# A two-layer decoder on one core: row-maximum shifts, value splits, softmax sums and token norms moved from VectorE to TensorE and ScalarE, a new hand-written order, and constant bf16 products in TensorE's waits

## The chip, the cores and the metric

One core of a Trainium2 chip runs the whole program. The core has five engines that matter here, each with a queue of its own that it works through strictly in order: TensorE (PE, with PEld for its weight loads), VectorE (DVE), ScalarE (ACT), GpSimd (POOL) and SyncE (SP, which issues transfers). They meet at semaphores. The metric is the device time of one execution in microseconds; the profile is of one such execution.

## The reference

The input is 32 sequences of 128 tokens with 128 features, a context of the same shape and a mask. Six steps follow one another, each wrapped as `x = layernorm(x + f(x))`:

```
x = LN(x + mamba_scan(x))              # conv, SiLU, B/C/delta, recurrence over 16 states, gate, projection
x = LN(x + windowed_cross_attn(x, ctx))  # 16 heads of 8, window of 16 keys, causal, softmax
x = LN(x + experts(x))                 # softmax gate, top 2 of 8 experts, plus a shared expert
x = LN(x + self_attn(x))               # one head, causal, softmax
x = LN(x + masked_cross_attn(x, ctx))  # softmax over 128 context rows, then a merge matrix
x = LN(x + bitlinear_ffn(x))           # 128 -> 512 -> 128 with rounded activations and ternary weights, GELU
```

All of it is fp32; a softmax is `exp(s - max(s)) / sum(exp(s - max(s)))`.

## The kernel before

The 32 sequences are worked in eight groups of four (512 tokens: a tile is 128 partitions by 512 columns). Each group passes through layers, written as generators that stop at `yield`: `front` (conv, B/C, delta), `scan` (16 states), `gates`, `keys` and `window` (windowed attention and the gate weights of the experts), `experts` (experts and self-attention) and `cross` (masked attention and the last feed-forward part). The groups are pipelined: in a full stage the scan of group g+3 runs beside the front of g+4, the window of g+2, the experts of g+1 and the cross part of g (L159 to L179). Three stages fill the pipeline, four full ones follow (the first written out, three as a loop, L169 to L173), then one without a front, and three draining stretches in which no scan is left: window, experts and cross; experts and cross; cross alone.

The order of the work on each engine is written out by hand in three tables, `FILL_SLOTS`, `SLOTS` and `DRAIN_SLOTS`: for each engine and layer, the places in the queue that its pieces take. `together` (L144) steps the generators in that order. A queue is in order, so a piece that waits holds up all pieces behind it on its engine.

What the change touches, by engine:

- VectorE. `scan_layer` (L1349) does per state the recurrence (L1365), the product `drive` (L1354) from the bank b_ps and the product `read` (L1378) from c_ps. Window attention finds the maximum of each score row (L1412) and subtracts it into SBUF (L1414), eight times a group. `shift` and `weigh` (L1311, L1318) do maximum, subtraction, sum, reciprocal and product for self- and cross-attention; L1543 is the sum of cross-attention. `front_layer` (L1331, L1334, L1337) splits B and C into three bf16 parts: it takes the first rounded part away, rounds the rest, and takes that away. L1467, L1470 and L1473 do the same for the gate weights, after a copy into comb3 (L1463). `token_norm` (L1517) applies a layer norm by token, twice a group. `start_group` (L1341) prepares the next scan.
- ScalarE. Copies out of PSUM, exponentials (window L1071, self-attention L1131, cross-attention L1148), SiLU and GELU, the decay factors of the scan (L1019), the scaling by the softmax sums in four pieces of 128 columns (L1156), and the split parts' copies (L989, L991, L1091, L1094, L1097).
- TensorE. fp32 products against weights; bf16 products with a selection matrix that spread one row of B or C over all partitions (L625, L628; they need `drive` and `read`); transposes as products with an identity. The weights `ident_b` and the constant `band_b` (L690) are bf16.
- GpSimd adds up `read` (L512) and makes head-masked keys (L521). SP loads the inputs and stores `out_tok` (L419).

## Time and profile before

| | us |
|---|---|
| median of three runs (1211.38 to 1213.33) | 1211.68 |
| the profiled execution | 1211.52 |
| its span, first to last instruction | 1209.8 |
| prologue (to the first drive product) | 0 to 43 |
| first scan stage | 43 to 124.0 |
| second and third stage | 124.0 to 236.9 to 358.1 |
| four full stages | 358.1, 492.1, 625.9, 759.0 to 892.1 |
| last scan stage | 892.1 to 1026.6 |
| draining stretches | 1026.6 to 1107, to 1158, to 1209.8 |

A stage is reckoned from one gated product (L1388) to the next; the draining stretches are cut where a group's last token norm begins. Over the span VectorE is busy 1043.8 us, TensorE 869.4, ScalarE 795.3 and GpSimd 571.7. A busy share over the span mixes stages with different limits, so the rows below are by stage. The granted clock of TensorE is given in parts of 2.4 GHz: 1.00 is that level throughout, 0.50 is the 1.2 GHz level throughout.

### The profile page before, as it was taken

What the parts mean: (1) busy time and instruction counts of PE and PEld (TensorE: products, weight loads), DVE (VectorE), ACT (ScalarE), POOL (GpSimd) and SP (SyncE); (2) the same over time, 40 slices, a digit from 0 to 9 for tenths busy, and PEclk for the clock granted to TensorE, in tenths of its full rate; (3) what the DMA queues carried; (4) which work ended last, traced back from release to release, by engine and by line L of the source; (5) the groups of instructions that cost most, each with busy time, mean ns of one, the idle gap of its engine ahead of it and who ended that gap; (6) DMA issues with size and microseconds to landing.
All of it is one profiled execution on the core that took longest, in us unless ns stands there. A gap on an engine that the chain in (4) does not pass through costs nothing. (4 is left out here: it accounts for less than half of the span.)

```text
span 1209.8 us, 15823 instructions
## 1 busy us (share of the span) xinstructions
PE 869.4 (72%) x5653; PEld 421.4 (35%) x5662; DVE 1043.8 (86%) x1505; ACT 795.3 (66%) x1165; POOL 571.7 (47%) x207
## 2 busy tenths in 40 slices
PE   6362786489748975898668974898577875987752
PEld 2120242134324432353334433443333333544331
DVE  4999898979998999899998999899998999476644
ACT  2553564387748775787758884887767674786733
POOL 4389584667454645365355636366336526200000
PEclk9575797589969996799869996899779686998975
DMA  6000000000000000000000000000000000000000
GB/s 166 1 9 0 9 10 1 9 9 2 1 0 20 1 1 0 27 12 1 1 26 11 0 0 0 26 11 0 0 18 12 1 1 9 12 1 9 12 9 9
DMA packets 29289, 13.56 MB, mean 11 GB/s; under 512 B 7512, under 2 KB 28848, under 8 KB 29232
## 3 DMA queue, kind: packets, MB, share of 16 engines
q1 hardware_dynamic: 17600, 8.77, 2.6%
q10 hardware_dynamic: 11632, 4.04, 1.3%
q8 instruction: 34, 0.56, 0.2%
q14 instruction: 23, 0.19, 0.1%
HBM read 10.71 MB, written 2.10 MB: 11 GB/s over the span
## 5 line engine op out<-in xcount | busy, mean ns | idle before, releaser
L512 POOL TENSOR_TENSOR y_sum<-y_sum,read 128x1024 f32<-128x1024 f32 x128 | 476.3, 3721 | 347.9 <-DVE read L1378 346.1
L1365 DVE TENSOR_TENSOR_SCAN state<-decay,drive 128x1024 f32<-128x1024 f32 x128 | 295.0, 2304 | 2.9 <-ACT decay L1019 1.3
L1019 ACT ACTIVATE decay<-delta,a_neg 128x1016 f32<-128x1016 f32 x128 | 144.4, 1137 | 55.5 <-DVE state L1365 43.3
L1354 DVE TENSOR_TENSOR drive<-du,b_ps 128x1024 f32<-128x1024 f32 x128 | 155.5, 1215 | 10.8 <-PE b_ps L625 8.6
L929 ACT ACT_TABLE_LOAD x118 | 151.4, 1283 | 12.4 <-issue 10.3
L1378 DVE TENSOR_TENSOR read<-state,c_ps 128x1024 f32<-128x1024 f32 x128 | 155.2, 1212 | 0.3
L521 POOL TENSOR_TENSOR k_heads<-kT,head_mask 128x1280 f32<-128x1280 f32 x32 | 82.5, 2577 | 143.3 <-PE win_ps L693 92.7
L628 PE MATMUL c_ps<-bc_split,sel 96*128 96x512 bf16 x128 | 59.4, 464 | 112.8 <-DVE read L1378 112.7
L628 PEld LDWEIGHTS c_ps<-bc_split,sel 96*128 96x128 bf16 x128 | 13.1, 102 | 172.2 <-DVE read L1378 147.1
L625 PE MATMUL b_ps<-bc_split,sel 96*128 96x512 bf16 x128 | 58.6, 458 | 18.4 <-DVE bc_split L1343 13.5
L693 PE MATMUL win_ps<-k_heads,qT 64*32 64x512 f32 x512 | 68.9, 608 | 0.0
L585 PE MATMUL last_ps<-xT,w_conv 128*128 128x512 f32 x128 | 61.0, 627 | 6.4 <-ACT xT L965 6.4
L1412 DVE TENSOR_REDUCE top<-win_ps 128x8 f32<-128x512 f32 x64 | 43.5, 680 | 14.3 <-PE win_ps L693 14.0
L800 PE MATMUL two_ps<-x,w_up 128*128 128x512 f32 x96 | 52.6, 630 | 2.1 <-DVE ak L1481 2.1
L1109 ACT ACTIVATE aq<-two_ps,up_col 128x512 f32<-128x512 f32 x56 | 38.5, 688 | 22.5 <-PE two_ps L800 20.6
L1481 DVE TENSOR_TENSOR ak<-aq,two_ps 128x512 f32<-128x512 f32 x48 | 32.6, 679 | 20.8 <-PE two_ps L805 20.8
L1071 ACT ACTIVATE probs<-probs 128x512 f32<-128x512 f32 x64 | 38.0, 626 | 14.6 <-DVE probs L1414 14.2
L1414 DVE TENSOR_TENSOR probs<-win_ps,top 128x512 f32<-128x512 f32 x64 | 44.3, 692 | 2.2
L702 PE MATMUL win_ps<-ident,probs 128*128 128x128 f32 x256 | 38.6, 292 | 8.5 <-ACT probs L1071 8.3
L684 PE MATMUL win_ps<-wt_xv,ctxT 128*64 128x128 f32 x512 | 44.1, 295 | 0.0
L802 PE MATMUL two_ps<-ak,w_down 128*128 128x512 f32 x84 | 43.8, 603 | 0.0
L1075 ACT ACTIVATE pT<-win_ps 128x512 f32<-128x512 f32 x64 | 35.8, 595 | 9.0 <-PE win_ps L702 8.9
(334 smaller groups left out, 1817.8 us busy)
## 6 DMA issues: line engine op xcount, KB each, us to landing
x_in<-in_x SPq DMA_DIRECT2D x8, 256.0 KB, 2.9
ctx_win<-in_ctx SPq DMA_DIRECT2D x8, 256.0 KB, 2.8
out_x<-out_tok SPq DMA_DIRECT2D x8, 256.0 KB, 2.2
ctx_tok<-in_ctx ACTq DMA_DIRECT2D x7, 256.0 KB, 2.9
last_tiles<-in_L_attn_conv_w SPq DMA_DIRECT2D x1, 512.0 KB, 5.0
last_tiles<-in_L_ffn_w ACTq DMA_DIRECT2D x2, 256.0 KB
w_down<-in_L_ffn_down_w ACTq DMA_DIRECT2D x1, 512.0 KB
w_up<-in_L_ffn_up_w SPq DMA_DIRECT2D x1, 512.0 KB, 6.5
```

The costliest lines, as they stand in the source:

```text
L512: pool.tensor_tensor(y_sum[:], y_sum[:], read[:, n % 2], ALU.add).then_inc(sem("y_sum"), 1)
L521: pool.tensor_tensor(k_heads[:], kT[:, b].unsqueeze(1).broadcast_to([P, PAIRS, PAD + L]), head_mask[:].unsqueeze(2).broadcast_to([P, PAIRS ...
L585: mm = pe.matmul(bank[:], w_conv[:, k, h * P:(h + 1) * P], xT[:, :, k:k + L], start=(k == 0), stop=(k == TAPS - 1))
L625: pe.matmul(b_ps[:], sel[:, n], bc_split[:], start=True, stop=True).then_inc(sem("b_ps"), 1)
L628: pe.matmul(c_ps[:], sel[:, NS + n], bc_split[:], start=True, stop=True).then_inc(sem("c_ps"), 1)
L693: mm = pe.matmul(win_ps[u][QB * c:QB * c + QB, :], qT[rows_u, b * L + QB * c:b * L + QB * c + QB], k_heads[rows_u, :, QB * c:QB * c + KW], ...
L800: pe.matmul(two_ps[1][:], w_up[:, i - 1], x2[:], start=True, stop=True).then_inc(sem("up_ps"), 1)
L929: act.preload_act_table_set(name)
L1019: act.activation(decay[:, n % 2, :, 1:], delta[:].rearrange("p h (b t) -> p (h b) t", b=NB)[:, :, 1:], ACT.Exp, scale=a_neg[:, n:n + 1]).t ...
L1354: dve.tensor_tensor(drive[:], du[:], b_ps[:].unsqueeze(1).broadcast_to(both), ALU.mult).then_inc(sem("drive"), 1)
L1365: dve.tensor_tensor_scan(state[:, n % 2].rearrange("p h t -> p (h t)"), decay[:, n % 2].rearrange("p s t -> p (s t)"), drive[:].rearrange( ...
L1378: dve.tensor_tensor(read[:, n % 2], state[:, n % 2], c_ps[:].unsqueeze(1).broadcast_to(both), ALU.mult).then_inc(sem("read"), 1)
```

## The change

The new tables give all pieces other places in the queues; of `SLOTS` these lines show the kind (new entries appear because TensorE's window part has eight more pieces a group and its cross and front parts three and two more):

```diff
-        "cross": (0, 3, 20, 26, 27, 73, 84, 85, 89, 90, 104),
+        "cross": (1, 3, 27, 29, 33, 84, 93, 97, 99, 100, 113, 116, 120, 125),
```

In words, by part:

- Window attention: VectorE writes the negated maxima; TensorE adds them to the scores in PSUM by an fp32 product of the identity with the maxima, repeated over the columns (`lower`); ScalarE's exponential reads PSUM.
- Self- and cross-attention: the maximum goes into the exponential as its bias, per sequence, and the same activation accumulates the row sums; four activations in place of one, no subtraction and no sum on VectorE.
- Split of B and C: TensorE subtracts the rounded parts in PSUM with bf16 products of a negated identity (`less_b`), ScalarE rounds and copies. The second dt product waits for the whole split. For the first group `start_group` moves into VectorE's prologue part.
- Split of the gate weights: on VectorE over 128x32 before the transpose, and comb3 becomes bf16; TensorE transposes the fp32 weights and the parts apart.
- Token norms: VectorE makes an offset `-mean * rstd`, ScalarE applies scale and offset in four activations.
- `keep_clock`: products of `ident_b` with `band_b`, 512 columns, into a bank that is free there, whose results nobody reads. In every group 3, 7 and 8 of them stand ahead of three waits in window and experts; beside a scan also 6 and three times 9 in the cross part; and for the last group further ones.

The diff, without the tables, the declarations and the set-up of `less_b` (the arguments of a line are as in the code; the first indentation is cut):

```diff
+def keep_clock(bank, count):
+    for _ in range(count):
+        pe.matmul(bank[:], ident_b[:], band_b[:].unsqueeze(1).broadcast_to([P, PAIRS, KW]), start=True, stop=True)
...
+    for part, (name, src) in enumerate((("bc_hi", bc_next), ("bc_mid", bc_mid))):
+        yield
+        pe.wait_ge(sem(name), g + 1)
+        pe.matmul(last_ps[0][0:SPLIT, :], less_b[:, part], src[:], start=False, stop=True, skip_group_check=True
+                  ).then_inc(sem("bc_rest"), 1)
...
-            pe.wait_ge(sem("bc_rest"), g * 3 + 1)
+            pe.wait_ge(sem("bc_next"), g + 1)
...
+    def lower(b, u):
+        pe.wait_ge(sem("xs_top"), g * (2 * NB) + 2 * b + u + 1)
+        pe.matmul(win_ps[u][:], ident[:], top[:, u * PAIRS:(u + 1) * PAIRS].unsqueeze(2).broadcast_to([P, PAIRS, KW]),
+                  start=False, stop=True, skip_group_check=True).then_inc(sem("xs_shift"), 1)
...
+        lower(b, 0)
+        yield
+        lower(b, 1)
+        yield
...
+    keep_clock(win_ps[1], 3)
...
+    keep_clock(win_ps[1], 7)
...
-        mm = pe.transpose(win_ps[1][0:SPLIT, b * L:(b + 1) * L], comb3[:, b].rearrange("p r e -> p (r e)"),
-                          ident[:])
+        pe.transpose(win_ps[0][0:EXPERTS, b * L:(b + 1) * L], lg[:, b], ident[:])
+    for b in range(NB):
+        mm = pe.transpose(win_psb[1][0:SPLIT, b * L:(b + 1) * L], comb3[:, b].rearrange("p r e -> p (r e)"),
+                          ident_b[:])
...
+    if final:
+        keep_clock(win_ps[0], 4)
...
+    keep_clock(two_ps[0], 8)
...
+    if final:
+        keep_clock(win_ps[0], 6)
...
+    if final:
+        keep_clock(win_ps[0], 2)
...
+    if final:
+        keep_clock(win_ps[0], 4)
...
+    if last:
+        keep_clock(win_ps[0], 5)
...
+    if last:
+        keep_clock(win_ps[0], 10)
...
+    if last:
+        keep_clock(win_ps[0], 2)
...
+    if last:
+        keep_clock(win_ps[0], 18)
...
+    if last:
+        keep_clock(win_ps[0], 4)
...
+    if last:
+        keep_clock(win_ps[0], 22)
...
+        if b == 0 and beside_gates:
+            keep_clock(last_ps[1], 6)
...
+            if last:
+                keep_clock(win_ps[0], 3)
...
+    for _ in range(3):
+        yield
+        if beside_gates:
+            keep_clock(last_ps[1], 9)
...
+    yield
+    act.wait_ge(sem("bc_rest"), g * 2 + 1)
+    if first:
+        act.wait_ge(sem("masks"), 1)
+    act.activation(bc_next[32:64, :], last_ps[0][32:64, :], ACT.Copy)
+    act.activation(bc_mid[64:96, :], last_ps[0][64:96, :], ACT.Copy).then_inc(sem("bc_mid"), 1)
+    yield
+    act.wait_ge(sem("bc_rest"), g * 2 + 2)
+    act.activation(bc_next[64:96, :], last_ps[0][64:96, :], ACT.Copy).then_inc(sem("bc_next"), 1)
...
-    yield
-    act.wait_ge(sem("bc_rest"), g * 3 + 1)
-    act.activation(bc_next[32:64, :], bc_rest1[32:64, :], ACT.Copy)
-    act.wait_ge(sem("bc_rest"), g * 3 + 3)
-    act.activation(bc_next[64:96, :], bc_rest2[64:96, :], ACT.Copy).then_inc(sem("bc_next"), 1)
...
-            p = probs[:, u * PAIRS:(u + 1) * PAIRS]
-            act.activation(p, p, ACT.Exp, scale=float(HD) ** -0.5).then_inc(sem("probs"), 1)
+            act.activation(probs[:, u * PAIRS:(u + 1) * PAIRS], win_ps[u][:].rearrange("p (h k) -> p h k", k=KW),
+                           ACT.Exp, scale=float(HD) ** -0.5).then_inc(sem("probs"), 1)
...
-    act.activation(combT[:], win_ps[1][0:EXPERTS, :], ACT.Copy)
-    act.activation(comb_split[:], win_ps[1][0:SPLIT, :], ACT.Copy).then_inc(sem("comb_hi"), 1)
-    yield
-    act.wait_ge(sem("comb_rest"), g * 3 + 1)
-    act.activation(comb_split[32:64, :], comb_rest1[32:64, :], ACT.Copy)
-    yield
-    act.wait_ge(sem("comb_rest"), g * 3 + 3)
-    act.activation(comb_split[64:96, :], comb_rest2[64:96, :], ACT.Copy).then_inc(sem("comb_split"), 1)
+    act.activation(combT[:], win_ps[0][0:EXPERTS, :], ACT.Copy)
+    act.activation(comb_split[:], win_psb[1][0:SPLIT, 0:T], ACT.Copy).then_inc(sem("comb_split"), 1)
...
-    act.activation(self_w[:], self_w[:], ACT.Exp, scale=float(D) ** -0.5).then_inc(sem("self_exp"), 1)
+    for b in range(NB):
+        mm = act.activation(self_w[:, b], two_ps[1][:, b * L:(b + 1) * L], ACT.Exp, scale=float(D) ** -0.5,
+                            bias=self_top[:, b:b + 1], accum_out=self_sum[:, b:b + 1])
+    mm.then_inc(sem("self_exp"), 1)
...
-    act.activation(cross_w, cross_w, ACT.Exp).then_inc(sem("cross_exp"), 1)
+    for b in range(NB):
+        mm = act.activation(cross_w[:, b], cross_w[:, b], ACT.Exp, bias=cross_top[:, b:b + 1],
+                            accum_out=cross_sum[:, b:b + 1])
+    mm.then_inc(sem("cross_exp"), 1)
...
-    yield
...
+    yield
+    act.wait_ge(sem("ss1"), g + 1)
+    for b in range(NB):
+        mm = act.activation(x5[:, b], last_ps[0][:, b * D:(b + 1) * D], ACT.Identity, scale=rs[:, b:b + 1],
+                            bias=token_off[:, b:b + 1])
+    mm.then_inc(sem("x5"), 1)
...
-    act.wait_ge(sem("ss1"), g + 1)
...
+    yield
+    if not first:
+        act.wait_ge(sem("out_stored"), g * 16)
+    act.wait_ge(sem("token_off"), g + 1)
+    for b in range(NB):
+        mm = act.activation(out_tok[:, b], merged[:, b], ACT.Identity, scale=rs[:, b:b + 1],
+                            bias=token_off[:, b:b + 1])
+    mm.then_inc(sem("out_tok"), 1)
...
-def shift(name, dst, src, top, steps):
-    dve.tensor_reduce(top[:], src, X, ALU.max).then_inc(sem(name + "_step"), 1)
-    dve.wait_ge(sem(name + "_step"), steps + 1)
-    dve.tensor_tensor(dst, src, top[:].unsqueeze(2).broadcast_to([P, NB, L]), ALU.subtract
-                      ).then_inc(sem(name + "_shift"), 1)
+def shift(name, src, top, steps=None, scale=1.0):
+    if scale == 1.0:
+        dve.tensor_reduce(top[:], src, X, ALU.max, negate=True).then_inc(sem(name + "_shift"), 1)
+    else:
+        dve.tensor_reduce(top[:], src, X, ALU.max).then_inc(sem(name + "_step"), 1)
+        dve.wait_ge(sem(name + "_step"), steps + 1)
+        dve.tensor_scalar(top[:], top[:], -scale, None, ALU.mult).then_inc(sem(name + "_shift"), 1)
...
-    dve.tensor_reduce(total[:], w, X, ALU.add).then_inc(sem(name + "_step"), 1)
-    dve.wait_ge(sem(name + "_step"), g * 3 + 2)
...
-    dve.wait_ge(sem(name + "_step"), g * 3 + 3)
+    dve.wait_ge(sem(name + "_step"), g * 2 + 2)
...
-def front_layer(g, first=False, beside_cross=False):
-    rest = last_ps[0][0:SPLIT, :]
-    dve.wait_ge(sem("bc_hi"), g + 1)
-    dve.tensor_tensor(bc_rest1[:], rest, bc_next[:], ALU.subtract).then_inc(sem("bc_rest"), 1)
-    yield
-    dve.wait_ge(sem("bc_rest"), g * 3 + 1)
-    dve.tensor_copy(bc_mid[:], bc_rest1[:]).then_inc(sem("bc_rest"), 1)
-    yield
-    dve.wait_ge(sem("bc_rest"), g * 3 + 2)
-    dve.tensor_tensor(bc_rest2[:], bc_rest1[:], bc_mid[:], ALU.subtract).then_inc(sem("bc_rest"), 1)
-    if first:
-        start_group(0)
...
-            dve.tensor_reduce(top[:, heads], s, X, ALU.max).then_inc(sem("xs_top"), 1)
-            dve.wait_ge(sem("xs_top"), g * (2 * NB) + 2 * b + u + 1)
-            dve.tensor_tensor(probs[:, heads], s, top[:, heads].unsqueeze(2).broadcast_to([P, PAIRS, KW]),
-                              ALU.subtract).then_inc(sem("xs_shift"), 1)
+            dve.tensor_reduce(top[:, heads], s, X, ALU.max, negate=True).then_inc(sem("xs_top"), 1)
...
-    dve.tensor_copy(comb3[:, :, :, 0:EXPERTS], lg[:].unsqueeze(2).broadcast_to([P, NB, 3, EXPERTS])
-                    ).then_inc(sem("comb3"), 1)
-    yield
-    dve.wait_ge(sem("comb_hi"), g + 1)
-    dve.tensor_tensor(comb_rest1, win_ps[1][0:SPLIT, :], comb_split[:], ALU.subtract).then_inc(sem("comb_rest"), 1)
-    yield
-    dve.wait_ge(sem("comb_rest"), g * 3 + 1)
-    dve.tensor_copy(comb_mid, comb_rest1).then_inc(sem("comb_rest"), 1)
-    yield
-    dve.wait_ge(sem("comb_rest"), g * 3 + 2)
-    dve.tensor_tensor(comb_rest2, comb_rest1, comb_mid, ALU.subtract).then_inc(sem("comb_rest"), 1)
+    dve.tensor_copy(comb3[:, :, 0, 0:EXPERTS], lg[:]).then_inc(sem("gating"), 1)
+    dve.wait_ge(sem("gating"), g * GATING + 15)
+    dve.tensor_tensor(score[:], lg[:], comb3[:, :, 0, 0:EXPERTS], ALU.subtract).then_inc(sem("gating"), 1)
+    dve.wait_ge(sem("gating"), g * GATING + 16)
+    dve.tensor_copy(comb3[:, :, 1, 0:EXPERTS], score[:]).then_inc(sem("gating"), 1)
+    dve.wait_ge(sem("gating"), g * GATING + 17)
+    dve.tensor_tensor(comb3[:, :, 2, 0:EXPERTS], score[:], comb3[:, :, 1, 0:EXPERTS], ALU.subtract
+                      ).then_inc(sem("comb3"), 1)
...
-    shift("cross", cross_w, cross_w, cross_top, g * 2)
+    shift("cross", cross_w, cross_top)
...
-    dve.tensor_reduce(cross_sum[:], cross_w, X, ALU.add).then_inc(sem("cross_step"), 1)
-    dve.wait_ge(sem("cross_step"), g * 2 + 2)
...
-    dve.tensor_tensor(ss[:], ss[:], rs[:], ALU.mult).then_inc(sem("ss1"), 1)
-    token_norm(1, x5, by_batch(last_ps[0][:]), "x5")
+    dve.tensor_tensor(ss[:], ss[:], rs[:], ALU.mult)
+    dve.scalar_tensor_tensor(token_off[:], mv[:, :, 0], -1.0, rs[:], ALU.mult, ALU.mult).then_inc(sem("ss1"), 1)
...
-    if not first:
-        dve.wait_ge(sem("out_stored"), g * 16)
-    token_norm(2, out_tok, merged, "out_tok")
-run(dve, "dve", front_layer, scan_layer, unused, unused, window_layer, experts_layer, cross_layer, prep_layer)
+    dve.wait_ge(sem("token_rs"), g * 2 + 2)
+    dve.scalar_tensor_tensor(token_off[:], mv[:, :, 0], -1.0, rs[:], ALU.mult, ALU.mult).then_inc(sem("token_off"), 1)
+run(dve, "dve", unused, scan_layer, unused, unused, window_layer, experts_layer, cross_layer, prep_layer)
```

## Rows read from the trace of the kernel before

**Rows 1.** Windows by stage: us from:to, length, busy us (instructions) per engine, granted clock.
```profile
124.00:236.90 112.90, 75.01 (x536) 31.17 (x536) 101.53 (x102) 57.47 (x78) 73.29 (x20) 0.74 0.02 5
236.90:358.10 121.20, 93.48 (x626) 42.33 (x626) 109.14 (x119) 84.34 (x110) 70.02 (x20) 0.87 0.02 5
...
625.90:759.00 133.10, 102.17 (x705) 50.86 (x705) 125.94 (x182) 97.89 (x145) 67.55 (x20) 0.88 0.03 8
892.10:1026.60 134.50, 99.35 (x674) 49.56 (x675) 122.51 (x176) 89.48 (x132) 67.64 (x20) 0.79 0.03 7
1026.60:1107.00 80.40, 70.31 (x624) 37.37 (x624) 51.61 (x123) 61.48 (x102) 9.30 (x4) 0.97 0.02 5
1107.00:1158.00 51.00, 40.54 (x166) 21.25 (x167) 30.14 (x80) 37.72 (x63) 0.00 (x0) 0.93 0.05 12
1158.00:1209.80 51.80, 20.11 (x82) 13.78 (x83) 21.48 (x68) 18.38 (x40) 0.00 (x0) 0.57 0.04 11
```

**Rows 2.** Waits of VectorE, 625.9 to 759.0: waited-for, us in total, times, longest.
```profile
DVE ak L1481 <- PE two_ps L805: 3.1, 3, 1.4
```

**Rows 3.** Windows inside the full stage, columns as in rows 1.
```profile
660.00:690.00 30.00, 29.11 (x292) 13.04 (x291) 28.65 (x36) 23.78 (x33) 19.91 (x7) 1.00 0.00 0
738.00:759.00 21.00, 9.77 (x29) 5.12 (x27) 20.46 (x33) 8.14 (x13) 14.54 (x4) 0.51 0.07 20
```

**Rows 4.** Grouped lines of VectorE, 625.9 to 759.0: xcount | busy us, mean ns.
```profile
L1414 DVE TENSOR_TENSOR probs<-win_ps,top 128x512 f32<-128x512 f32 x8 | 5.5, 691 | 0.3
...
L1517 DVE TENSOR_SCALAR last_tiles<-last_ps,mv,rs 128x128 f32<-128x128 f32 x4 | 1.4, 404 | 0.0
...
L1517 DVE TENSOR_SCALAR out_tok<-last_tiles,mv,rs 128x128 f32<-128x128 f32 x4 | 1.1, 344 | 0.1
...
L1315 DVE TENSOR_TENSOR last_tiles<-last_tiles,cross_top 128x512 f32<-128x512 f32 x1 | 0.7, 691 | 0.0
...
L1337 DVE TENSOR_TENSOR squares_scan<-resid_scan,bc_mid 96x512 f32<-96x512 f32 x1 | 0.7, 676 | 0.0
...
L1331 DVE TENSOR_TENSOR resid_scan<-last_ps,bc_next 96x512 f32<-96x512 f32 x1 | 0.7, 656 | 0.0
...
L1334 DVE CAST bc_mid<-resid_scan 96x512 bf16<-96x512 f32 x1 | 0.4, 416 | 0.0
...
L1463 DVE COPY comb<-lg 128x96 f32<-128x96 f32 x1 | 0.2, 209 | 0.0
```

**Rows 5.** Timeline of TensorE in the full stage: start us, us, engine, line.
```profile
634.45 0.38 PE L628 MATMUL c_ps<-bc_split,sel 96*128 96x512 bf16 x1
634.67 1.02 PE L654 MATMUL win_ps<-ctxT,wt_xk 128*128 128x512 f32 x2
635.53 0.38 PE L625 MATMUL b_ps<-bc_split,sel 96*128 96x512 bf16 x1
...
756.19 0.63 PE L625 MATMUL b_ps<-bc_split,sel 96*128 96x512 bf16 x1
756.62 0.63 PE L628 MATMUL c_ps<-bc_split,sel 96*128 96x512 bf16 x1
```

**Rows 6.** Timeline, full stage (first three) and last draining stretch.
```profile
652.50 1.06 PE L873 MATMUL last_ps<-ctx_tok,last_tiles 128*128 128x128 f32 x8
...
732.65 0.61 PE L916 MATMUL last_ps<-ident,last_tiles 128*128 128x128 f32 x4
...
734.27 0.61 PE L916 MATMUL last_ps<-ident,last_tiles 128*128 128x128 f32 x4
...
1169.16 2.07 PE L873 MATMUL last_ps<-ctx_tok,last_tiles 128*128 128x128 f32 x8 [0.69 <-ACT last_tiles L1151]
...
1171.27 1.14 ACT L1156 ACTIVATE last_tiles<-last_ps,cross_sum 128x128 f32<-128x128 f32 x4 [2.16 <-PE last_ps L873]
...
1196.01 1.06 PE L916 MATMUL last_ps<-ident,last_tiles 128*128 128x128 f32 x4
...
1198.24 1.06 PE L916 MATMUL last_ps<-ident,last_tiles 128*128 128x128 f32 x4
```

137 lines of the change are left out of this document (68 added, 69 removed).

## The prediction

> **What bounds the kernel now.** I read the stretches between two gated products `y_sum * g_res` (L1388) first, because one such stretch is one stage of the pipeline. The stretch from 625.9 to 759.0 us is a full stage and stands for four (three from the loop, one written out ahead of it, 133.1 to 134.0 us each). VectorE is busy 125.94 of its 133.10 us; TensorE 102.17, ScalarE 97.89, GpSimd 67.55 [rows 1]. So VectorE sets the full stage: its queue has 7.2 us of idle time left in it. The view of waits says what that idle time is: the largest entry is 3.1 us for an expert's product from TensorE, the rest small gaps [rows 2]. The two filling stages are alike, 101.53 of 112.90 and 109.14 of 121.20 us, and the last scan stage has 122.51 of 134.50 [rows 1]. The three draining stretches are different: in the first TensorE is busy 70.31 of 80.40 us at a granted clock of 0.97; in the last no engine is busy for half of 51.80 us, and the clock is 0.57 [rows 1]. That last stretch is a chain of short steps, each waiting for the one before.
>
> Inside the full stage TensorE's load is uneven. From 660 to 690 us it is busy 29.11 of 30 us, and from 738 to 759 us only 9.77 of 21, at a clock of 0.51, that is mostly at the 1.2 GHz level [rows 3]. What is added to TensorE must therefore land in the late part, or displace something into it.
>
> **The change part by part: VectorE.** Per full stage the grouped lines give the removed work [rows 4]. The eight subtractions of the window scores (L1414) take 5.5 us. Two subtractions of a row maximum and two softmax sums over 128x512, of which one L1315 row stands, take 4 x 0.69 = 2.8. The three-way splits of B/C and of the gate weights lose four 96x512 operations like L1331 (0.66 to 0.69 each, together 2.7) and two casts like L1334 (2 x 0.42 = 0.8). The copy into comb3 (L1463) is 0.2; the two token norms (L1517) are 1.4 + 1.1 = 2.5. Sum removed: 14.5 us. Added are four small gating steps, one scaling of the self-attention maximum and two token offsets, seven at about the 0.2 us of the L1463 row [rows 4]: 1.4 us. Net 13.1 us of 125.94. The negated maxima cost the same as the plain ones; I take that as nothing either way.
>
> **TensorE.** The window shift becomes an accumulating fp32 product of 512 columns ("lower"). At 2.4 GHz such a product occupies the engine for 0.86 us (634.67 to the next start at 635.53), and a bf16 one of 512 columns for 0.22 (634.45 to 634.67) [rows 5]. Eight lowers are 6.9 us a stage, two subtractions of the B/C parts 0.4, and four more transposes for the gate weights 0.6 (four take 0.61 [rows 6]): 7.9 us of real work. The constant products are 3 + 7 + 8 + 6 + 27 = 51 a stage: 11.2 us at 0.22, but 21.9 us at the 1.2 GHz spacing of 0.43 (756.19 to 756.62) [rows 5]. They are queued ahead of waits, so each costs nothing while the awaited result is late; once it isn't, everything behind them on the in-order queue is late too, the b_ps and c_ps spreads of the scan first of all. The 27 sit beside the last scan steps, where 11 us are free [rows 3], and that stretch's own work speeds up if they raise the clock. Real work is then 110 us at the old clock, some 102 with the late stretch at 2.4 GHz (its 9.77 us and the neighbours' cold work halved). TensorE stays below VectorE's 112.8, but no longer far below. This is where I give part of the gain back.
>
> **ScalarE.** Sixteen short activations a stage (two token norms and two exponentials, each cut in four) come in; four of this width took 1.14 us at L1156 [rows 6], so 4.6 us, without deducting the two whole exponentials and two copies that they replace. The accumulated softmax sums hide there. 97.89 + 4.6 plus one more B/C copy makes at most 104 us, again under VectorE. A row of one L1156 has one per-partition operand; the norms have two. The Trainium skill ("ScalarE: Activation LUTs", section "What ACT_TABLE_LOAD costs") speaks against splitting into such pieces: each per-partition operand adds about 93 ns to an activation. By it the eight norm pieces would cost 0.8 us a stage more, still hidden in full stages, and in the last stretch add 0.8 us to the sum; no row here shows two operands.
>
> **Queues.** The store on SP now waits for ScalarE's out_tok in place of VectorE's. On ScalarE the next decay stands behind out_tok; it also needs delta, which VectorE issues after the token offset, so that wait adds nothing unless the offset itself slips. GpSimd's queue has only its two streams interleaved anew and 65 us idle a stage.
>
> **The sum, against the profiled execution's 1211.52 us** (median of the three runs 1211.68, so the same):
> - Four full stages: of 13.1 us I keep 12, the other 1.1 going to TensorE waits: 48. Bounds: 3 each if those waits take over (below), 16 if idle time shrinks as well.
> - Last scan stage: without the front split (L1331, L1334, L1337: 0.66 + 0.42 + 0.68 = 1.8 [rows 4]) the net is 11.3; I take 10.5.
> - Second and third stages: window, both splits and comb give 5.5 + 3.5 + 0.2 - 0.8 = 8.4, with self-attention 9.6; I take 8 and 9.
> - First scan stage: the front split, 1.5 of 1.8. Prologue: 0, between -1.8 (the split leaves VectorE) and +2.5 (the second dt product now waits for the whole split; three copies, each bounded by the 1.14 of rows 6, and two products of 0.43, less 1.8).
> - First draining stretch: 0. TensorE has 10 us free and gets 6.9 of lowers and 18 products (4 us); against that the gate-weight split loses its VectorE and ScalarE hand-overs. Bounds -6 and +8.
> - Second: -2, between -4 and +1. Last: -5. There, the 8-part product L873 took 2.07 us against 1.06 in the full stage, so 1.0 each for it and for the merge of the same shape; the round of hqT took 2.23 us (1196.01 to 1198.24) against 1.62 (732.65 to 734.27), three times 0.6 [rows 6]; some 1.3 for the other transposes (estimate from the same halving) and 0.7 for the shift, less 0.8 for the longer exponential and the extra offset. Between -8 and +2.
>
> Together 48 + 10.5 + 8 + 9 + 1.5 + 0 + 0 + 2 + 5 = 84, so about 1127 us.
>
> **Rivals.**
> 1. TensorE takes the bound. For it: the saturated 30 us [rows 3] and the in-order queue. Against: a full stage idles 31 us there today. If 110 us of real work keep the 20 us of those waits that the products don't fill, a stage is 130 us and gains 3. Then 4 x 3 + 3 + 8 + 1.5 + 7, about 32: near 1180 (1170 to 1205).
> 2. Slower: the products run at the 1.2 GHz level and outlast their waits. Then 102.2 + 7.9 + 21.9 = 132 us of TensorE work plus some 10 of waits that products cannot cover is 142 a stage, 9 more than now; over five stages +45, near 1255. It decides once products and lowers together lengthen TensorE's stage by over 31 us or stand in front of scan spreads for longer than a scan step covers. Against: products beside the late scan steps raise the very activity whose lack goes with the 0.51 [rows 3].
> 3. The clock is not raised in steady part and drain: the late stretch stays near 0.5, the last stretch loses some 4 of its 5 us and the second its 2, and the full stages 1 to 2 each. About 1140; it lies in the range.
> 4. More than the sum: the new order also removes idle time, 16 a stage and half of the filling stages' 11 to 12 us: 1127 - 16 - 12, near 1098 or less.
>
> **How the numbers follow.** Forecast (1098 to 1155, rival 3 in it at 0.1): 0.70. Rival 1: 0.17. Rival 2: 0.07. Rival 4 below 1098: 0.06. The range 1098 to 1172 leaves out rivals 2 and 4 and most of rival 1's upper half, close to 0.2. A measurement of this kernel can tell about 0.2%, 2.4 us, from no change. Faster takes all but rival 2 and a sliver of rival 1: 0.91; same 0.02; slower 0.07.
>
> **What would show it.** A full stage of about 121 us with VectorE near 113 busy; no VectorE 128x512 subtraction for scores; TensorE's clock near 1.0 in the last 20 us of a stage and in the last stretch; the last stretch near 47 us. Wrong if VectorE's waits for b_ps, c_ps or expert products grow to 10 us or more a stage (rival 1), if constant products end later than the result that they wait for (rival 2), or if the late clock stays near 0.5 (rival 3).

## The result, and the profile after

The median of 20 runs of the changed kernel is 1208.56 us (1193.36 to 1213.48), of 20 runs of the kernel before in the same series 1211.88 (1209.39 to 1213.33). The ratio is 0.9931 (95% interval 0.9909 to 0.9954): 0.7% faster, where 7% was forecast. That ratio leaves out five runs of the changed kernel, those over 1.5% above its fastest; the medians of all runs differ by 0.3%. The profiled run is one of the short ones, 1193.83 us with a span of 1192.1.

Stage by stage, cut at the gated product (L1440 now) as before, the columns as in [rows 1]; the last four windows lie inside the full stage, as in [rows 3]:

```profile
122.30:227.00 104.70, 74.95 (x570) 31.92 (x568) 95.10 (x91) 58.22 (x79) 73.98 (x20) 0.86 0.02 6
227.00:345.00 118.00, 99.14 (x668) 46.06 (x667) 104.94 (x108) 83.40 (x116) 70.02 (x20) 0.93 0.02 5
609.90:742.60 132.70, 113.87 (x778) 54.54 (x778) 116.80 (x161) 99.32 (x164) 66.60 (x20) 1.00 0.03 9
873.80:1007.20 133.40, 111.92 (x759) 53.48 (x759) 114.59 (x163) 94.45 (x156) 66.63 (x20) 0.94 0.03 9
...
1007.20:1089.90 82.70, 75.78 (x647) 39.62 (x647) 39.49 (x106) 56.87 (x113) 9.29 (x4) 0.98 0.02 5
1089.90:1143.50 53.60, 43.77 (x192) 22.28 (x192) 25.60 (x71) 42.17 (x86) 0.00 (x0) 1.00 0.04 12
1143.50:1192.10 48.60, 31.71 (x156) 16.64 (x154) 16.84 (x56) 22.89 (x56) 0.00 (x0) 0.84 0.04 11
...
651.00:685.00 34.00, 33.67 (x274) 15.22 (x275) 29.12 (x37) 24.66 (x38) 21.92 (x6) 1.00 0.00 0
685.00:702.00 17.00, 15.46 (x116) 6.66 (x114) 14.88 (x17) 15.85 (x22) 6.84 (x3) 1.00 0.00 0
702.00:742.60 40.60, 27.82 (x156) 15.64 (x156) 37.20 (x67) 25.29 (x51) 17.54 (x5) 1.00 0.03 9
720.00:742.60 22.60, 15.38 (x86) 8.25 (x84) 20.27 (x29) 12.07 (x20) 15.18 (x4) 1.00 0.06 16
```

The reader is to see three things. VectorE's busy time in the full stage fell by 9.1 us, from 125.94 [rows 1] to 116.80, and the stage by 0.4. The clock did rise, from 0.88 to 1.00, and at the end of a stage from 0.51 [rows 3] to 1.00. And VectorE, which was busy for all but 7 us, now stands idle for 16 of 132.7 while no other engine is full either. Its waits, columns as in [rows 2], are many small ones; the expert's product has grown from 3.1 to 4.2 us, the row maxima that wait for scores are the next:

```profile
DVE ak L1527 <- PE two_ps L819: 4.2, 4, 2.6
DVE top L1464 <- PE win_ps L693: 2.9, 5, 1.0
DVE y_sum L1440 <- issue: 1.4, 1, 1.4
```

The chain of work that ended last, for the stretches from 650 to 685, 685 to 702 and 702 to 742.6 us (share of the stretch by engine and line; "issue" is time in which the engine waited for nothing that the profile shows):

```profile
by line: PE last_ps L580 20.6%; PE win_ps L693 11.3%; PE two_ps L814 8.5%; PE win_ps L700 8.1%; PE two_ps L816 7.4%; PE win_ps L684 6.7%; PE win_ps L707 5.0%; PE last_ps L599 4.9%; PE last_ps L586 4.9%; PE win_ps L715 4.1%; PE c_ps L628 2.8
...
by line: ACT L972 24.3%; issue 22.3%; PE win_ps L755 6.7%; ACT decay L1066 6.7%; ACT pT L1122 6.4%; DVE resid_win L1466 4.5%; ACT qT L998 4.1%; ACT aq L1150 4.1%; PE win_ps L707 4.0%; ACT qT L1000 3.8%; ACT qT L1004 3.7%; ACT probs L1117 3.
...
by line: DVE state L1417 21.8%; issue 19.1%; DVE read L1430 14.6%; DVE drive L1406 6.4%; DVE peak L1616 5.4%; DVE last_tiles L1621 3.4%; DVE delta L1397 2.8%; DVE last_tiles L1625 2.6%; DVE stats L1552 2.2%; DVE x L1371 2.1%; DVE self_top L
```

The chain changes engines inside one stage: 35 us on TensorE, 17 mostly on ScalarE (a quarter of it loads of function tables, L972), 40 on VectorE. VectorE's time is on it mainly in the last part. The new lowering products (L700) are on it too, 8.1% of 35 us, 2.8 us: part of what left VectorE came back on TensorE's piece of the chain.

### The profile page after: what moved, and what is told of

It is laid out like the page before. It is cut to its first block, busy times and chain, and to the rows that moved or that the text cites. A ratio compares the mean times of both kernels' runs of the same rounds, so it can differ in the third digit from the quotient of the medians.

```text
span 1192.1 us, 16946 instructions
## 1 busy us (share of the span) xinstructions
PE 954.1 (80%) x6236; PEld 451.9 (38%) x6236; DVE 962.4 (81%) x1348; ACT 810.6 (68%) x1321; POOL 567.8 (48%) x208
## 4 chain that ended last, share of the span: by engine, by line
PE 37%; DVE 21%; ACT 17%; issue 6%; POOL 0%; ACTq 0%; DVEq 0%
DVE state L1417 5%; ACT L972 4%; DVE read L1430 4%; PE win_ps L693 4%; PE last_ps L580 3%; PE two_ps L814 3%; ACT decay L1066 2%; PE win_ps L684 2%; PE win_ps L700 2%; PE two_ps L816 2%; DVE drive L1406 2%; PE win_ps L707 1%; ACT L1066 1%; PE win_ps L662 1%; PE win_ps L715 1%
## 5 line engine op out<-in xcount | busy, mean ns | idle before, releaser
L503 POOL TENSOR_TENSOR y_sum<-y_sum,read 128x1024 f32<-128x1024 f32 x128 | 471.3, 3682 | 368.3 <-DVE read L1430 361.2
L1417 DVE TENSOR_TENSOR_SCAN state<-decay,drive 128x1024 f32<-128x1024 f32 x128 | 303.2, 2369 | 5.3 <-ACT decay L1066 3.2
L972 ACT ACT_TABLE_LOAD x106 | 136.0, 1283 | 12.3 <-issue 10.5
L628 PE MATMUL c_ps<-bc_split,sel 96*128 96x512 bf16 x128 | 53.5, 418 | 72.3 <-DVE read L1430 72.2
L625 PE MATMUL b_ps<-bc_split,sel 96*128 96x512 bf16 x128 | 53.5, 418 | 20.0 <-DVE bc_split L1395 11.7
L700 PE MATMUL win_ps<-top,ident 128*128 128x512 f32 x128 | 63.8, 609 | 2.1 <-DVE top L1464 2.1
L1117 ACT ACTIVATE probs<-win_ps 128x512 f32<-128x512 f32 x64 | 37.3, 596 | 24.7 <-PE win_ps L700 23.7
L526 PE MATMUL win_ps<-band_b,ident_b 128*128 128x512 bf16 x169 | 43.2, 392 | 0.0
```

The source lines that it names most:

```text
L503: pool.tensor_tensor(y_sum[:], y_sum[:], read[:, n % 2], ALU.add).then_inc(sem("y_sum"), 1)
L700: pe.matmul(win_ps[u][:], ident[:], top[:, u * PAIRS:(u + 1) * PAIRS].unsqueeze(2).broadcast_to([P, PAIRS, KW]), start=False, stop=True, s ...
L972: act.preload_act_table_set(name)
L1417: dve.tensor_tensor_scan(state[:, n % 2].rearrange("p h t -> p (h t)"), decay[:, n % 2].rearrange("p s t -> p (s t)"), drive[:].rearrange( ...
```

## Experiments

Four theories stood when these runs were planned. A: TensorE's queue, with the lowers in it, sets the full stage. B: the constant products outlast their waits. C: the written order sets it, a chain that goes over the engines. D: the clock or longer instructions set it, not the order. E came later: the order must also keep apart VectorE and GpSimd. All kernels ran beside the kernel before on the same chip. "Full stage" below is the range over the four, "clock" the granted clock there.

**The changed kernel again**, without an edit.

> The changed kernel itself once more, for the others to be compared with in the same call. All theories expect 1193 to 1213 us as before. If the spread comes from the granted clock, a run near 1208 shows it at 0.917 and one near 1193 at 0.936, and the windows by stage of the profiled one say in which stage the two differ.

Ratio 0.9956 (0.9925 to 0.9988). The profiled run took 1206.87 us, and against the 1193.83 of the first profile every stage is alike within 1.7 us but the second, 116.2 against 104.7:

```profile
121.00:237.20 116.20, 85.22 (x571) 35.12 (x570) 98.56 (x91) 58.47 (x80) 71.02 (x21) 0.76 0.02 5
```

Of the 13.0 us between these two runs 11.5 are made in that one stage, at a clock of 0.76 against 0.86. The two had parted before it began: the first gated product came at 122.3 us in the short run and at 124.0 in the long one. `order_steady` and `lock_steady` below, whose code is the same up to the full stages, show the same pairs, 122.4 us with a second stage of 104.8, and 124.0 with 116.2. What parts them is open.

**Products taken out, and put alone into the kernel before.** In `no_products` every count is 0; `before_products` has the products at the same places and counts in the order of before.

```
-                for _ in range(count):
+                for _ in range(0):
```

> All constant products are left out; nothing else changes. Theory A (TensorE's queue is full from some 627 to 702 us of a full stage, with real work, and that sets the stage): the products stand behind that stretch, so full stages stay within 2 us of 132, and the clock falls in the last 40 us of a stage and in the drain; total from equal to 10 us slower than the changed kernel. Theory B (the products outlast their waits): full stages shorten by 5 to 11 us, total 1140 to 1175. Theory C (the order of the pieces and the chain at the end of a stage set it): no change beyond the drain, which gets 4 to 8 us longer.

> The kernel before with the constant bf16 products alone, at the same places of TensorE's program and with the same counts as in the changed kernel, the order otherwise that of before. If the products' clock is worth 4 to 5 us a stage by itself (as leaving them out of the changed kernel cost), full stages fall from 133.1 to 128 to 130 and the run to 1185 to 1200. If VectorE sets the stage of before, a faster TensorE hides behind it: full stages 132 to 134, the run 1205 to 1213. If the products only delay TensorE in the old order: over 134 a stage and 1215 or more.

Without products: ratio 1.0080 (1.0050 to 1.0109), full stages 134.5 to 137.3 at clocks of 0.85 to 0.88, draining 188.5 us against 184.9. One full stage:

```profile
628.10:765.10 137.00, 112.93 (x722) 55.32 (x722) 115.79 (x161) 99.43 (x164) 66.57 (x20) 0.87 0.03 7
```

B falls: in the changed order the products are worth 2 to 5 us a stage. In the order of before they cost: ratio 1.0086 (1.0066 to 1.0107), full stages 134.3 to 136.5, with the clock up from 0.88 to 0.94.

```profile
625.00:761.40 136.40, 111.55 (x757) 54.66 (x756) 126.33 (x183) 97.77 (x144) 67.52 (x20) 0.94 0.03 8
```

In this stage three of the seven groups of products kept TensorE busy after the awaited result was there, for 0.7, 1.5 and 3.7 us. In the last case the copy for the B spread (L1377) had ended at 758.47, and the spread (L626) came behind nine products at 762.08:

```profile
758.19 0.28 DVE L1377 COPY bc_split<-bc_next 96x512 bf16<-96x512 bf16 x1
...
758.55 3.70 PE L532 MATMUL last_ps<-band_b,ident_b 128*128 128x512 bf16 x9
762.08 0.38 PE L626 MATMUL b_ps<-bc_split,sel 96*128 96x512 bf16 x1
```

In the four full stages of the changed kernel no group did so by more than 0.13 us; TensorE mostly waits on after them, as here for 2.05 us:

```profile
722.13 2.11 PE L526 MATMUL last_ps<-band_b,ident_b 128*128 128x512 bf16 x9
726.29 0.39 PE L628 MATMUL c_ps<-bc_split,sel 96*128 96x512 bf16 x1 [2.05 <-DVE read L1430]
```

So the products fit the order that they were placed in; in the other one the higher clock did not make up for them.

**Two parts of the change undone.** `bf16_lower` keeps the maxima in bf16, which shortens the lowers on TensorE; `shift_back` subtracts the maximum on VectorE again.

```
+        top = sb("top", [P, HEADS], BF16)
...
+                    pe.matmul(win_ps[u][:], ident_b[:], top[:, u * PAIRS:(u + 1) * PAIRS]...
```

```
+                        dve.tensor_tensor(probs[:, heads], s, top[:, heads]..., ALU.subtract).then_inc(sem("xs_shift"), 1)
...
-                    pe.matmul(win_ps[u][:], ident[:], top[:, u * PAIRS:(u + 1) * PAIRS]...
```

> The negated row maxima are written in bf16 and added by a bf16 product (0.22 us in place of 0.86, eight times a group); a softmax is the same for any constant taken off a row. Theory A: 5.1 us less in the full stretch of TensorE, so each of the five stages with a full load shortens by 3 to 5 us, total 15 to 30 us less than the changed kernel. Theories B and C: under 1 us a stage, total within 5 us.

> Only the window shift is undone: VectorE subtracts into SBUF again, TensorE has no lowers. TensorE loses 6.9 us a full stage, VectorE gains 5.5 (116.8 to 122). Theory A: full stages 128 to 132 us, total 0 to 20 us less than the changed kernel, in spite of the work given back to VectorE. Theory C, and my forecast's own idea that VectorE's work sets the stage: full stages 3 to 6 us longer, total 15 to 30 us more.

Ratios 1.0094 (1.0064 to 1.0124) and 1.0189 (1.0129 to 1.0249). In `bf16_lower` full stages took 132.5 to 139.4 us; the best, the second, had TensorE busy for 111.1 us, 4.1 less than in that stage of the changed kernel, and was 0.2 shorter. In `shift_back` VectorE was busy 4 to 6 us longer, 120.6 to 122.8, and the first two full stages took 132.8 and 133.8 us with 5.5 to 5.8 us less on TensorE, the later two 135.6 and 137.5. A falls as far as these runs go: less TensorE work shortened nothing, though most of the other stages also ran at a lower clock.

**VectorE's time alone.** `before_less` is the test of the prediction's main step. `before_less_small_pool` adds a GpSimd that is busy for 25 us a stage in place of 67 (second diff; `order_small_pool` and `after_small_pool` have the same).

```
-  dve.tensor_reduce(top[:, heads], s, X, ALU.max).then_inc(sem("xs_top"), 1)
-  dve.wait_ge(sem("xs_top"), g * (2 * NB) + 2 * b + u + 1)
-  dve.tensor_tensor(probs[:, heads], s, top[:, heads]..., ALU.subtract).then_inc(sem("xs_shift"), 1)
+  dve.tensor_reduce(top[:, heads], s, X, ALU.max).then_inc(sem("xs_shift"), 1)
```

```
-  pool.tensor_tensor(y_sum[:], y_sum[:], read[:, n % 2], ALU.add)...
+  pool.tensor_tensor(y_sum[:, :, 0:8], y_sum[:, :, 0:8], read[:, n % 2, :, 0:8], ALU.add)...
```

> The kernel before, its order and everything else kept, but the window layer's subtraction of the maximum left out and nothing put in its place: eight VectorE instructions of 0.69 us fewer in a stage (5.5 us of its 125.9), and the exponential reads the scores from PSUM. This prices VectorE time alone. If VectorE sets the full stage, as the prediction had it, 5 of the 5.5 us come back: 128 to 129 a full stage, the run 1178 to 1190. If the stage of before is a chain that changes engines, a part of it comes back: 131 to 133 a stage, the run 1196 to 1208. None: 133 and more.

> before_less with GpSimd's instructions cut to eight columns of each row. In before_less VectorE lost 5.5 us and the stage 0; 2.9 us came back as VectorE instructions that lasted longer beside GpSimd's (the scans 2.0, the last difference of the split 0.9) and some 2.6 as waits for TensorE. If the exclusion took the gain: 128 to 131 a full stage. If the chain holds the stage without it: 132 to 134.

Ratios 0.9946 (0.9932 to 0.9961) and 0.9889 (0.9874 to 0.9903). Full stages of `before_less`: 133.8, 134.0, 133.3, 133.1, against 134.0, 133.8, 133.1, 133.1 before. Of 5.5 us of VectorE nothing came back in a full stage; the run's 5 to 6 us are from the other stages (the second 3.2, the last scan stage 2.4). Its window, and two of VectorE's grouped lines (xcount | busy us, mean ns):

```profile
623.30:756.60 133.30, 103.17 (x705) 50.71 (x705) 123.55 (x175) 97.69 (x145) 67.39 (x20) 0.88 0.03 8
```

```profile
L1365 DVE TENSOR_TENSOR_SCAN state<-decay,drive 128x1024 f32<-128x1024 f32 x16 | 38.7, 2416 | 0.2
...
L1337 DVE TENSOR_TENSOR squares_scan<-resid_scan,bc_mid 96x512 f32<-96x512 f32 x1 | 1.6, 1593 | 0.0
```

Even the busy time fell by 2.4, not 5.5: some instructions now last longer, the scan 2416 ns for 2292 before, the split's difference 1593 ns for the 676 of [rows 4]. That this is GpSimd beside them, and that it is not what ate the gain, `before_less_small_pool` shows: VectorE at 120.6 with the scans at 2284 ns, the stage as long as ever.

```profile
747.80:881.00 133.20, 103.04 (x706) 50.83 (x706) 120.60 (x174) 97.65 (x145) 25.32 (x20) 0.88 0.03 7
```

What VectorE saved became waits for TensorE. For the expert's product, the B spread and the tiles of a token norm they add up to 4.1 us before (3.1 of [rows 2] and the first line here), 7.1 in `before_less` and 9.8 in `before_less_small_pool` (the other lines):

```profile
DVE drive L1354 <- PE b_ps L625: 1.0, 1, 1.0
...
DVE ak L1479 <- PE two_ps L806: 5.4, 3, 2.3
DVE drive L1355 <- PE b_ps L626: 3.1, 4, 0.9
DVE stats L1504 <- PE last_ps L884: 1.3, 1, 1.3
```

**The same in the changed order.** `after_no_max` leaves out maximum and lower (first diff); `after_no_top` leaves out the maximum and puts products of zero in the lower's place (second diff); `after_small_pool` cuts GpSimd.

```
-                        dve.tensor_reduce(top[:, heads], s, X, ALU.max, negate=True).then_inc(sem("xs_top"), 1)
...
-                    pe.matmul(win_ps[u][:], ident[:], top[:, u * PAIRS:(u + 1) * PAIRS]...
```

```
+                    for _ in range(4):
+                        mm = pe.matmul(win_ps[u][:], zero_b[:], band_b[:]..., start=False, stop=True, ...)
+                    mm.then_inc(sem("xs_shift"), 1)
```

> The changed kernel with the window's maximum left out altogether: no maximum on VectorE (eight of 0.69 us, 5.5 a stage), no lowering product on TensorE (eight of 0.86, 6.9 a stage), and the exponential follows the scores directly. If one engine's busy time sets the full stage, one of the two comes back: 125 to 128 a stage. If the stage is held by a chain that goes over the engines in the written order, as before_less has it for the kernel before (5.5 us of VectorE taken out of a full stage, 0 gained): 130 to 133 a stage, or longer where TensorE's clock falls in its longer waits.

> The changed kernel with the window's maximum left out, and TensorE kept as busy as it was: each of the eight lowering products of 0.86 us becomes four products of a zero matrix by the constant band in bf16 (4 x 0.22), added to the scores, which wait for no VectorE instruction. VectorE loses eight of 0.69 us (5.5 a full stage), TensorE nothing. The mirror of before_less in the changed order, with the clock held: if VectorE's time sets the stage there, 127 to 128 a full stage; if VectorE holds only the part of the chain that it had in the changed kernel's profile (about a third of the stage), 130 to 132; 132 to 133 if none of it comes back.

> The changed kernel with GpSimd's instructions cut to eight columns of each row. order_steady gained 8 us a stage from that, since its VectorE waited 10 us for GpSimd there. The changed kernel's order keeps the two apart (its VectorE instructions lasted 1 to 2 us a stage longer than alone), so 130 to 133 a full stage; 125 to 128 if the exclusion is what holds its stage.

Ratios 0.9995 (0.9975 to 1.0015), 0.9893 (0.9870 to 0.9916) and 0.9919 (0.9903 to 0.9935). `after_no_max` leaves out 5.5 us of work on VectorE and 6.9 on TensorE, and has full stages of 132.8 to 136.3 at clocks of 0.91 to 0.96: longer. At these clocks TensorE is busy as long as in the changed kernel, 111.5 to 116.3 us. With the clock mostly held (0.95 to 1.00), `after_no_top` has 131.2 to 132.5, the four together 2.3 us less than in the changed kernel (528.8 to 526.5) for 22 us of VectorE. A smaller GpSimd gives 131.5 to 134.4, nothing. One stage of `after_no_top`:

```profile
744.30:875.50 131.20, 113.42 (x795) 54.72 (x794) 110.84 (x155) 99.39 (x164) 66.59 (x20) 1.00 0.03 9
```

VectorE is idle for 20 of 131 us here, and TensorE for 18. No engine's busy time fills this stage.

**Other orders.** The same parts, only the tables' numbers changed; a row of `order_steady`, TensorE's front pieces:

```
-        "front": (37, 48, 54, 64, 67, 71, 72, 85),
+        "front": (34, 46, 51, 63, 75, 79, 80, 82),
```

> The changed kernel with every part of it kept, and only the order of the pieces on the four engines in the steady table planned anew (each layer's own pieces stay in their order, none is added or left out; fill and drain tables as changed). Theory C, the written order sets the full stage: in the changed kernel a full stage takes 132.7 us though VectorE is busy for 116.8 of it and TensorE for 113.9, and the stretches in which TensorE (651 to 685), ScalarE (685 to 702) and VectorE (702 to 742) are full follow one another; an order that lets them lie beside each other takes the stage to between 124 and 129 with the same busy times, and the run to between 1165 and 1195. Theory A, TensorE's queue with the lowering products sets the stage whatever the order: 131 to 133. Theory D, what a full stage loses is the clock or the durations and not the order: the stage stays at 131 to 133 too, or VectorE's busy time rises above 120.

> The changed kernel with all parts kept and the steady, the fill and the drain tables planned anew (another steady order than in order_steady, found in the same way). Theory C: the full stages 124 to 129 as there, and the first two scan stages, of 79.3 and 104.7 in the changed kernel's profile, lose up to 10 us each where their order and not VectorE's busy time set them: the run between 1130 and 1170. Without an effect of the order (A or D): 1190 to 1212 as the changed kernel.

> The kernel before with only its steady table planned anew in the same manner. If VectorE's busy time (125.9 of 133.1 us in a full stage) bounds it, no order can go under 126; theory C expects 130 to 133 a stage, a gain of 0 to 3 us a stage and a run between 1195 and 1212, so that what the change's parts are worth shows only where the order fits them. If it gains as much as order_steady does (6 or more a stage), the parts of the change bring nothing and the order all.

All slower: 1.0177 (1.0118 to 1.0236), 1.0235 (1.0218 to 1.0252), 1.0422 (1.0404 to 1.0439), with full stages of 138.5 to 139.9, 138.5 to 138.9 and 143.7 to 144.0. The order matters by 6 to 11 us a stage, but not as I expected. VectorE became busier with the same instructions (window of `order_steady`, then VectorE's timeline: start, us, and GpSimd's in the same stretch):

```profile
625.00:763.50 138.50, 120.96 (x774) 57.59 (x773) 127.24 (x162) 105.86 (x168) 65.34 (x20) 0.93 0.03 8
```

```profile
739.62 2.59 DVE L1390 TENSOR_TENSOR self_w<-self_w,self_sum 128x512 f32<-128x512 f32 x1
751.83 1.87 DVE L1632 SCALAR_TENSOR_TENSOR token_off<-mv,rs 128x4 f32<-128x4 f32 x1
758.58 3.27 DVE L1399 TENSOR_TENSOR du<-delta,xi 128x1024 f32<-128x1024 f32 x1
...
751.33 2.35 POOL L503 TENSOR_TENSOR y_sum<-y_sum,read 128x1024 f32<-128x1024 f32 x1 [2.50 <-DVE read L1430]
757.29 3.47 POOL L503 TENSOR_TENSOR y_sum<-y_sum,read 128x1024 f32<-128x1024 f32 x1 [3.61 <-DVE read L1430]
```

The 128x4 token offset started at 751.83, half a microsecond after GpSimd's sum, and ended with it at 753.70. In the changed kernel the same instructions, with no GpSimd instruction beside them, took 0.69, 0.16 and 1.23 us, and there another one, L1582, is the one that met GpSimd (2.00 us; 0.73 in `order_steady`):

```profile
718.60 0.69 DVE L1390 TENSOR_TENSOR self_w<-self_w,self_sum 128x512 f32<-128x512 f32 x1
...
737.85 0.16 DVE L1632 SCALAR_TENSOR_TENSOR token_off<-mv,rs 128x4 f32<-128x4 f32 x1 [0.60 <-ACT rs L1216]
739.40 1.23 DVE L1399 TENSOR_TENSOR du<-delta,xi 128x1024 f32<-128x1024 f32 x1
...
619.08 2.00 DVE L1582 COPY_PREDICATED last_tiles<-mask_tok,masked_val 128x512 f32<-128x512 uint8 x1
```

The Trainium skill ("SBUF — State Buffer", section "Who interferes with whom") says that a VectorE instruction with two inputs in SBUF and a GpSimd instruction that reads SBUF exclude one another for the whole instruction, whichever issues first. The traces agree: VectorE's step waited above, and the other way round GpSimd's sum, 2.35 us above, took 4.28 in the same run at 744.55, where a scan had started 0.15 us before it.

**Orders that know the exclusion.** `lock_steady` and `lock_all` change the tables' numbers alone, as above.

> order_steady with GpSimd's two instructions cut to eight columns of each row (so most of the sum over states and of the key masking is left out), so that GpSimd is busy for some us a stage and not 65. Theory E: what spoilt order_steady is VectorE waiting for GpSimd; its busy time per full stage falls from 127.3 to between 113 and 117 and the stage from 138.6 to between 125 and 130. If the clock (0.94 there against 1.00) or TensorE's 120 us spoilt it: 135 to 139, with VectorE's busy time about as in order_steady or lower without effect.

> The changed kernel, all parts kept, only the steady table planned anew, this time with a rule that the order of order_steady had not known: a GpSimd instruction and a VectorE instruction with two operands in SBUF never run at once, the later one waits for the other's end (in order_steady the product that makes du took 3268 ns against 1225 in the changed kernel, the last step of the token offsets 1869 against 163, with a GpSimd instruction beside it, and VectorE's busy time per full stage rose from 116.8 to 127.3). Theory E, the order must fit both the chain of engines and this exclusion: VectorE's busy time stays at 115 to 118 and the full stage takes 127 to 131, the run 1180 to 1205. Theory C without the exclusion would give 124 to 127. If the written order of the changed kernel was already the best that the parts allow: 132 to 135.

> As lock_steady, with the fill and drain tables planned anew by the same rule. Theory E: full stages 127 to 131; the first scan stage up to 4 us shorter than the 79 to 81 of the changed kernel and the second up to 7 shorter than its 105 or 116; the run 1160 to 1195. If the clock of the second stage and not its order sets that stage, it stays at 105 or 116.

`order_small_pool` (0.9837, 0.9816 to 0.9858, with work left out) has VectorE back at 113.8 and full stages of 131.3, 135.0, 130.2 and 130.4, 4 to 9 us less each: the exclusion is most of what spoilt `order_steady`.

```profile
616.50:746.70 130.20, 117.11 (x781) 57.03 (x782) 113.84 (x162) 105.31 (x168) 21.20 (x20) 0.96 0.03 9
```

`lock_steady` kept VectorE at 114.5 to 115.2 as planned and still took 135.1 to 137.9 a full stage, ratio 1.0068 (1.0042 to 1.0093); `lock_all` 131.4 to 138.9, ratio 1.0019 (1.0002 to 1.0035). Two rounds of the same loop in `lock_all` differ in the clock, 0.91 against 0.95, and in VectorE's busy time, 118.63 against 116.37; the next run tests the clock:

```profile
482.70:621.60 138.90, 122.36 (x782) 59.83 (x784) 118.63 (x163) 103.34 (x167) 60.32 (x20) 0.91 0.04 11
754.60:886.00 131.40, 115.20 (x773) 56.50 (x775) 116.37 (x161) 102.44 (x166) 62.31 (x20) 0.95 0.02 6
```

**More products.** `lock_clock` fills the waits of that order's cold stretches, `after_second` those of the changed kernel's second stage.

```
+                        if second and n < NS - 1:
+                            keep_clock(two_ps[0], 5)
                         pe.wait_ge(sem("read"), g * NS + n + 1)
```

> lock_all with more constant products in TensorE's waits at the end of a full stage, where its clock fell to 0.50 (12 for 6 ahead of the token product's transposes, 16 for 9 in the three pieces between the spreads, 3 ahead of each wait for the quantised tokens, 6 ahead of the scan's mean and of the first B spread), and those of after_second in the second stage. Full stages of lock_all took 131.4 to 138.9 us at clocks of 0.95 to 0.91, with VectorE busy for 116 to 118. If the clock is what the new order lost: clock 0.98 to 1.00, full stages 126 to 130, the run 1150 to 1180, the fastest kernel here. If the products outlast the waits or the chain holds the stage whatever the clock: full stages 132 and more, the run 1190 or more.

> The changed kernel with more constant products in its second scan stage alone: five ahead of each of fifteen waits of the C spreads, eight ahead of the query product (into a bank that no layer uses yet in that stage). In the profiles of the changed kernel this stage took 104.7 us at a mean clock of 0.86 in a run of 1193.8, and 116.2 at 0.76 in a run of 1208.4, all other stages alike. If the clock alone parts these two, the stage is held at 100 to 107 in every run, the median falls to between 1188 and 1197 and the runs lie within 8 us of each other. If the long stage has another cause, the runs still spread over 1193 to 1213.

Ratios 1.0101 (1.0084 to 1.0118) and 0.9984 (0.9975 to 0.9993). `lock_clock` got its clock, 0.98 to 1.00, and full stages of 136.1 to 139.4: now products outlasted their waits. In this stage the `read` that the C spread (L624) waits for ended at 882.32, and 32 products stood ahead of the spread until 886.83. How much of the stage that costs is not shown.

```profile
760.00:896.10 136.10, 125.44 (x835) 61.20 (x835) 116.97 (x161) 103.16 (x167) 62.49 (x20) 0.99 0.02 7
```

```profile
881.10 1.22 DVE L1437 TENSOR_TENSOR read<-state,c_ps 128x1024 f32<-128x1024 f32 x1
...
879.76 7.07 PE L522 MATMUL last_ps<-band_b,ident_b 128*128 128x512 bf16 x32
886.67 0.38 PE L624 MATMUL c_ps<-bc_split,sel 96*128 96x512 bf16 x1
```

`after_second` has its second stage at 110.7 us with a clock of 0.92, above the 104.7 that the changed kernel reached at 0.86, and runs within 5 us of each other (1206.75 to 1211.58). So a higher clock was not enough for a short stage, but whether the clock parts the changed kernel's short and long runs is not settled by it: twelve of its fifteen groups of five products kept TensorE from the next C spread for 0.2 to 1.4 us after the awaited `read`, as here, where the `read` had ended at 162.25:

```profile
161.04 1.21 DVE L1435 TENSOR_TENSOR read<-state,c_ps 128x1024 f32<-128x1024 f32 x1
...
163.46 1.25 PE L526 MATMUL two_ps<-band_b,ident_b 128*128 128x512 bf16 x5
164.54 0.38 PE L628 MATMUL c_ps<-bc_split,sel 96*128 96x512 bf16 x1
```

Its full stages, whose code is the changed kernel's, moved as well, to 131.9 to 136.4 at 0.93 to 0.98. A longer second stage alone does not do that: in `after_again` they stayed at 131.2 to 132.7. Why they moved is open.

No version that computes everything beat the changed kernel.

## Why the prediction was wrong, step by step

- **"VectorE sets the full stage."** This step failed, and with it "of 13.1 us I keep 12". The rows were read rightly: 125.94 of 133.1 us busy [rows 1], 7 us of small waits [rows 2]. What they do not say is that shorter VectorE work would shorten the stage. `before_less` took 5.5 us out and the stage kept 133.1; `before_less_small_pool` adds that GpSimd didn't eat it. The time saved turned into waits for TensorE, 9.8 us there for 4.1: the results that VectorE works on next came no earlier. Four full stages gained 5.2 us together (534.0 to 528.8) where 48 stood in the sum, the last scan stage 1.1 for 10.5.
- **The size of VectorE's relief.** The removed rows cost what [rows 4] say, but busy time fell by 9.1, not 13.1. Some 2.1 us are instructions that became longer in the new order: L1582, which met GpSimd, by 1.3, the sixteen scans by 0.7, L1601 by 0.2. The other 2 us were not busy time before: neighbours overlap in the trace, so VectorE's instructions add up to 136.2 us before and 124.9 after, 10.2 and 8.1 more than it is busy. The forecast had neither term: it added up rows and priced every instruction as if it ran alone.
- **TensorE.** Its sum held: 102 of real work and 11.2 of products make 113; the trace has 113.87. The clock rose to 1.00 at the end of a stage as forecast, so rival 3 falls, though the last stretch reached 0.84 from 0.57 and not nearly 1.0. Rival 2's mechanism isn't in the full stages either; `before_products` and `lock_clock` show it in other orders. Rival 1 named a stage of 130 us, near the 132.7 found, but TensorE does not bound it as a whole: it has 19 us to spare, and VectorE's waits for the expert's product are 4.2 us where 10 were to show that rival. What holds of it is that the chain runs through TensorE's full stretch.
- **Other scan stages.** The second gained 8.2 for 8 in the first profiled run and lost 3.3 in the other, so the hit is luck; the third gained 3.2 for 9; prologue and first stage together 1.7 for 1.5 in the one run and nothing in the other. For the third stage `before_less` shows the same failing as for a full one: VectorE was busy 5.2 us less and the stage took 0.7 longer. Its second stage did shorten, by 3.2 us for 3.5 of VectorE.
- **Draining.** Together 1.7 us longer, where 7 less was forecast. By the windows shown it is +2.3, +2.6 and -3.2 us for 0, -2 and -5; cut where the first piece of `out_tok` begins in both kernels, +1.6, +2.2 and -2.0. In the last stretch the eight-part product fell from the 2.07 us of [rows 6] to 1.16, as forecast, and two of the four hqT rounds reached 0.61. ScalarE's token norm took 1.65 us against 1.11 on VectorE; that term was missing from the sum. Four products also ended 1.0 us after the xqT that L935 waits for, so that it started at 1166.38 and not at 1165.61.

```profile
1153.20 1.16 PE L902 MATMUL last_ps<-ctx_tok,last_tiles 128*128 128x128 f32 x8 [0.26 <-ACT last_tiles L1198]
...
1159.17 1.50 ACT L1228 ACTIVATE last_tiles<-last_ps,token_off,rs 128x128 f32<-128x128 f32 x4 [0.50 <-DVE token_off L1598]
...
1176.42 1.09 PE L955 MATMUL last_ps<-ident,last_tiles 128*128 128x128 f32 x4 [2.30 <-DVE last_tiles L1621]
...
1182.62 0.61 PE L955 MATMUL last_ps<-ident,last_tiles 128*128 128x128 f32 x4
...
1187.75 1.65 ACT L1265 ACTIVATE out_tok<-last_tiles,token_off,rs 128x128 f32<-128x128 f32 x4 [0.29 <-DVE token_off L1632]
```

- **The cited rule** on per-partition operands holds: the four pieces of the first norm, with two operands (L1228), took 1.50 us against the 1.14 with one [rows 6], both read from PSUM. That is 0.36 us more; the Trainium skill ("ScalarE: Activation LUTs", section "What ACT_TABLE_LOAD costs") has about 93 ns for each operand, 0.37 for four pieces. The 1.65 us of `out_tok` are read from SBUF.

What is shown: neither VectorE's time nor GpSimd's exclusion sets the full stage by itself, TensorE's doesn't as far as it could be parted from its clock (`bf16_lower`, `shift_back`), and the order with the same parts moves it by 6 to 11 us. That a chain over the engines holds it is read from the changed kernel's chain and not tested link by link. The profile of the kernel before resolves only 16% of its span in that view; there the waits of `before_less` show that TensorE's results come no earlier when VectorE has less to do, but which links hold its 133 us stays open. Whether any order of these parts goes under 130 us with the clock kept stays open too. So does the cause of the second stage's two lengths.

## What to carry to other kernels

Before costing a saving on the fullest engine, ask whether the work that starts after it can start earlier: read the chain over a whole stage, and where the profile doesn't give it, leave the work out once and time that. Treat a hand-written order, the instructions that exclude one another and the filler that holds the clock as one design; here none of them, moved alone, made the kernel faster.
